# Batch items behind both score products, residual tiles in the last quads' steps, the shared weights split during attention, and VectorE's block turn reading the value products' bank

### What does this kernel compute?

```python
def attn(x):                                     # x: 8 x 512 x 256
    q, k, v = (split_heads(x @ w + b, 16) for w, b in qkv)   # 16 heads
    scores = einsum('bhsd,bhtd->bhst', q, k) * 0.25
    scores = where(causal, -inf, scores)
    out = einsum('bhst,bhtd->bhsd', softmax(scores), v)
    return merge_heads(out) @ w_o + b_o
x = layernorm(x + attn(x))
swiglu = lambda h, w1, w2, w3: silu(h @ w1.T) * (h @ w3.T) @ w2.T
p, sel = top_1(sigmoid(clip(x @ router_w.T + routing_bias, -50, 50)))
switched = p * swiglu(x, ew1[sel], ew2[sel], ew3[sel])
total = clip(0.5 + p + 1e-8, 0.5, 2.0)
x = layernorm(x + 0.5 / total * swiglu(x, sw1, sw2, sw3) + switched / total)
```

### What does the change do?

In a step, both score products and the exponentials now come ahead of an item. VectorE turns the value products straight from their bank, behind the step's maximum and its part of the item; ScalarE's copy is gone, and the next value products wait for the turn. The first batches are turned in the middle of the projection of the batch before, not two ahead. The stacks' rows of ones are filled by four memsets of all partitions instead of eight of 32. The drain has 20 steps, and each from the second on carries a step of the residual tiles (19, before 6). The first eight tiles turn their normed rows in bank 7, the later ones in banks 4 and 5; logits start at tile step 15, two tiles a step. GpSimd splits the shared weights in 16 pieces, two a quad in quads 24 to 31, loaded in quads 22 and 23, instead of beside the residual tiles. The shared network's first group of rows is split during the residual tiles, its first two chunks are multiplied in their last steps, and the low part of the second group is made ahead of the choice of experts. Buffers move so that these can live at once.

```diff
-        O_COPY, O_SPLIT, O_DEN, O_SCALE, O_BACK = (S_LAG + n for n in (9, 10, 11, 12, 14))
+        O_SPLIT, O_DEN, O_SCALE, O_BACK = (S_LAG + n for n in (9, 10, 11, 13))
...
+            return 2 * ((2 * s + 1) % 3 if s < UNITS else 2 * (s % 2))
         def unit(s, lag=0):
...
+        LOGITS_FROM, X1_ALONE = 15, 8
+        def x1_bank(T):
+            return 4 + T % 2 if T >= X1_ALONE else 7
         def tile_step(body, s):
-            body(lambda lag: s - lag if 0 <= s - lag < TT else None)
-        def tile_rounds(body):
+            body(lambda lag, n=TT: s - lag if 0 <= s - lag < n else None)
+        def logits_by(s):
+            return min(2 * max(s + 1 - LOGITS_FROM, 0), max(s - LOGIT_LAG + 1, 0))
+        def tile_rounds(body, then=None):
             for s in range(len(FIRST_STEPS), TT + LOGIT_LAG):
                 tile_step(body, s)
...
-        ITEM_BANK, SHARED_AT = 7, 23
+        ITEM_BANK, SHARED_AT = 7, 22
         item_steps = {U + step + ITEM_PERIOD * (b - LATE - 1): (b, i) for b in range(LATE + 1, B)
                       for i, step in enumerate(ITEM_STEPS)}
...
+            turn(0)
             for b in range(LATE):
-                turn(b)
-            for b in range(LATE):
-                project(b)
-                if b + 2 <= LATE:
-                    turn(b + 2)
+                project(b, turn)
...
+        FIRST_STEPS = range(UNITS + 1, STEPS)
         def rounds(body, residual=None):
...
+            def split_shared(i):
+                a, b = (n * SLOT // CUTS for n in (i % CUTS, i % CUTS + 1))
+                high, low = w_split[:, a:b], w_split[:, SLOT + a:SLOT + b]
+                if i == 0:
+                    pool.wait_ge(shared_in, 16 * CUTS)
+                if i == CUTS:
+                    pool.wait_ge(split_step, 1)
+                if i < CUTS:
+                    some = pool.tensor_tensor(high, raw_shared[:, a:b], zeros[:, 0:1].broadcast_to([P, b - a]), ALU.add)
+                else:
+                    some = pool.tensor_tensor(low, raw_shared[:, a:b], high.bitcast(F32), ALU.subtract)
+                if i == CUTS - 1:
+                    some.then_inc(split_step, 1)
+                if i == 2 * CUTS - 1:
+                    some.then_inc(split_done, 1)
...
-                if s % U == 0 and SHARED_AT <= s // U < SHARED_AT + CUTS // 2:
-                    for i in range(2):
-                        load_shared(2 * (s // U - SHARED_AT) + i)
+                if s % U == 0 and SHARED_AT <= s // U < SHARED_AT + 2:
+                    for i in range(CUTS // 2):
+                        load_shared(CUTS // 2 * (s // U - SHARED_AT) + i)
+                turn, r = divmod(s - (SHARED_AT + 2) * U, U)
+                if 0 <= turn < CUTS and r in (0, 2):
+                    split_shared(2 * turn + r // 2)
...
             rounds(step, residual)
-            def split_shared(i):
-                a, b = (n * SLOT // CUTS for n in (i % CUTS, i % CUTS + 1))
-                high, low = w_split[:, a:b], w_split[:, SLOT + a:SLOT + b]
-                if i == 0:
-                    pool.wait_ge(shared_in, 16 * CUTS)
-                    pool.wait_ge(o_normed, QUADS)
-                    for n in range(2):
-                        pool.wait_ge(att_in[B - 1][n], 16 * QH * NQ // 2)
-                if i == CUTS:
-                    pool.wait_ge(split_step, 1)
-                if i < CUTS:
-                    some = pool.tensor_tensor(high, raw_shared[:, a:b], zeros[:, 0:1].broadcast_to([P, b - a]), ALU.add)
-                else:
-                    some = pool.tensor_tensor(low, raw_shared[:, a:b], high.bitcast(F32), ALU.subtract)
-                if i == CUTS - 1:
-                    some.then_inc(split_step, 1)
-                if i == 2 * CUTS - 1:
-                    some.then_inc(split_done, 1)
-            def rest(at):
-                residual(at)
-                if (T := at(LOW_LAG)) is not None and T >= LOGIT_LAG:
-                    n = TT - LOGIT_LAG
-                    for i in range((T - LOGIT_LAG) * 2 * CUTS // n, (T - LOGIT_LAG + 1) * 2 * CUTS // n):
-                        split_shared(i)
-            tile_rounds(rest)
+            tile_rounds(residual)
...
+            def split_group(g):
+                wait(act, s_gate, CH * g)
+                for k in range(KD):
+                    act.activation(sx_hi[:, k].rearrange("p (t n) -> p t n", t=NT), x1T[:, g * NT:(g + 1) * NT, k], ACT.Copy
+                                   ).then_inc(sx_high, 1)
+            def split_tails():
+                act.wait_ge(split_done, 1)
+                for low in range(2):
+                    both = w_split[:, low * SLOT:low * SLOT + UPW].bitcast(F32).rearrange("p (k a i) -> p k a i", k=KD, a=2)
+                    act.activation(w_tail[:, low], both[:, :, :, I - LAST:I], ACT.Copy).then_inc(tail_copied, 1)
             def residual(at):
-                if at(0) == 0:
-                    act.wait_ge(v_ready, QUADS)
                 if (T := at(STD_LAG)) is not None:
                     r = T % RING
...
+                    act.activation(x1T[:, T], ps[:, x1_bank(T), 0:D].rearrange("p (k n) -> p k n", k=KD), ACT.Copy
                                    ).then_inc(x1T_copied, 1)
+                if at(0) == TT // 2:
+                    act.wait_ge(x1T_copied, NT)
+                    split_group(0)
+                if at(0) == TT // 2 + NT:
+                    split_tails()
...
                     act.activation(m_rows[:], ps[0:NPART * QH * NT, 7, 0:P], ACT.Copy).then_inc(m_copied, 1)
+                if gu := unit(s, S_LAG):
+                    g, u = gu
+                    j, r, n = S_UNITS[u]
+                    w = S - j * P
+                    act.wait_ge(scored, U * g + u + 1)
+                    wait(act, pv_done, NT * (g - 1) + j + 1 if g else 0)
+                    dst = probs[j].rearrange("p (f r) n -> p f r n", f=2)[:, :, r:r + n].rearrange("p f r n -> p f (r n)")
+                    act.activation(dst, ps[:, s_slot(s):s_slot(s) + 2, 0:n * w], ACT.Exp, scale=SCALE).then_inc(exped, 1)
                 if (n := late_piece(s)) is not None and n < 4:
                     high_part(LATE, n, LATE_BANKS[n])
...
                     elif i < KD + 4:
                         high_part(b, i - KD, ITEM_BANK)
-                if (g := quad_at(s, O_COPY)) is not None:
-                    act.wait_ge(pv_done, NT * (g + 1))
-                    wait(act, o_split, g)
-                    act.activation(o_sb, ps[:, 6], ACT.Copy).then_inc(o_copied, 1)
-                if gu := unit(s, S_LAG):
...
             for q in range(NQ):
-                for f in range(2):
-                    some = v.memset(k_st[q][HALF * f + HALF // 2:HALF * (f + 1)].bitcast(F32), 1.0)
-                some.then_inc(ones_rows, 1)
+                v.memset(k_st[q].bitcast(F32), 1.0).then_inc(ones_rows, 1)
             for k in range(KD):
...
+            def low_group(g):
+                for k in range(KD):
+                    v.wait_ge(sx_high, KD * g + k + 1)
+                    v.tensor_tensor(sx_lo[:, k].rearrange("p (t n) -> p t n", t=NT), x1T[:, g * NT:(g + 1) * NT, k],
+                                    sx_hi[:, k].bitcast(F32).rearrange("p (t n) -> p t n", t=NT), ALU.subtract
+                                    ).then_inc(sx_low, 1)
...
-                    v.wait_ge(v_ready, QUADS)
+                if at(0) == TT // 2 + 1:
+                    low_group(0)
                 if (T := at(STD_LAG)) is not None:
                     st = stats[T % RING]
...
                         keep_v(b, i - KD - 4, ITEM_BANK)
+                if (g := quad_at(s, O_BACK)) is not None:
+                    v.wait_ge(o_scaled, g + 1)
+                    if g >= 2:
+                        v.wait_ge(att_in[(g - 2) // NQ][g % 2], 16 * QH * ((g - 2) % NQ // 2 + 1))
+                    v.transpose(o_norm[g % 2], o_rows).then_inc(o_normed, 1)
+                if (g := quad_at(s, O_SPLIT)) is not None:
+                    v.wait_ge(pv_done, NT * (g + 1))
+                    wait(v, o_normed, g)
+                    v.transpose(o_rows, ps[:, 6]).then_inc(o_split, 1)
+                if (g := quad_at(s, O_DEN)) is not None:
+                    v.wait_ge(o_split, g + 1)
+                    wait(v, o_scaled, g)
+                    v.reciprocal(rden[:], o_rows.rearrange("p (n r) -> p n r", r=32)[:, :, DH]).then_inc(den_turned, 1)
...
+                if g > 1:
+                    low_group(g)
                 for c in range(CH):
                     shared_chunk(g, c)
                     if g and c == 3:
                         add_shared(g - 1)
                 if g == 0:
+                    low_group(1)
                     choose_expert()
...
                     pe.wait_ge(wqkv_low, KD)
                 pe.wait_ge(xT_low, KD * (b + 1))
                 for m in range(4):
+                    if m == 2:
+                        turn(b + 1)
...
```

(156 more changed lines are left out.)

12 lines of the change are left out of this document (4 added, 8 removed).

### Where does the old version spend its time?

How to read it: one execution, slowest core, us unless ns; L and a number is a source line. 1 busy time by engine, 2 the same in 40 slices (tenths; PEclk the granted TensorE clock), 3 DMA queues, 4 the chain that set the end, 5 groups by cost and what they waited for, 6 DMA issues and landing times.

```text
span 928.5 us, 19170 instructions
## 1 busy us (share of the span) xinstructions
PE 853.2 (92%) x6675; PEld 663.3 (71%) x6675; DVE 580.9 (63%) x1120; ACT 516.2 (56%) x786; POOL 455.7 (49%) x696
## 2 busy tenths in 40 slices
PE   5999898989899999889879999999899999999993
PEld 4765555555555445479768888888799999999992
DVE  6766767777777888467464455444366665656552
ACT  3335655555556666778623333333277777777761
POOL 4123434343435554669206678311647366169751
PEclk9979999999999999999799999999999999999997
DMA  5755454646354754200002324101432243111330
GB/s 201 230 185 181 141 187 128 207 127 206 105 193 138 207 163 130 59 12 2 1 1 91 102 86 160 51 24 40 154 133 90 87 143 123 55 36 56 131 97 8
DMA packets 65434, 103.88 MB, mean 112 GB/s; under 512 B 11197, under 2 KB 44222, under 8 KB 64448
## 3 DMA queue, kind: packets, MB, share of 16 engines
q1 hardware_dynamic: 58800, 72.22, 25.9%
q0 software_dynamic: 6544, 30.45, 9.3%
HBM read 58.51 MB, written 40.18 MB: 106 GB/s over the span
## 4 chain that ended last, share of the span: by engine, by line
PE 71%; DVE 14%; issue 4%; SPq 4%; ACT 2%; POOL 2%; DMA 1%; POOLq 0%; ACTq 0%; DVEq 0%
PE ps L1472 15%; PE ps L1404 12%; DVE negmax L981 6%; PE ps L1186 5%; PE ps L1347 4%; PE ps L1332 4%; PE ps L1286 3%; PE ps L1194 3%; PE ps L1482 3%; PE ps L1483 3%; PE ps L1457 3%; PE ps L1485 2%; DVE negmax L983 2%; PE ps L1428 2%; PE ps L1427 2%
## 5 line engine op out<-in xcount | busy, mean ns | idle before, releaser
L816 ACT ACTIVATE arena<-ps 128x1024 f32<-128x1024 f32 (+1 forms) x192 | 166.3, 882 | 79.9 <-PE ps L1332 78.4
L981 DVE TENSOR_REDUCE negmax<-ps 128x2 f32<-128x768 f32 (+1 forms) x128 | 138.2, 1082 | 52.9 <-PE ps L1291 52.5
L1472 PE MATMUL ps<-w_split,xh 128*128 x456 | 124.8, 381 | 0.4 <-issue 0.4
L623 POOL TENSOR_TENSOR idle<-zeros 128x1 f32<-128x1 f32 x128 | 24.7, 193 | 183.5 <-ACT arena L816 183.2
L1404 PE MATMUL ps<-sx_hi,w_split 128*128 128x512 f32 x320 | 102.4, 402 | 9.9 <-DVE sx_lo L1075 9.9
L1332 PE MATMUL ps<-q_st,k_st 50*128 50x256 f32 (+3 forms) x512 | 92.3, 387 | 14.2 <-DVE negmax L981 10.7
L1286 PE MATMUL ps<-k_st,q_st 48*128 48x256 f32 (+3 forms) x512 | 97.3, 391 | 0.7 <-DVE negmax L981 0.4
L1472 PEld LDWEIGHTS ps<-w_split,xh 128*128 128x128 f32 x456 | 82.4, 188 | 13.3 <-issue 0.9
L1286 PEld LDWEIGHTS ps<-k_st,q_st 48*128 48x128 f32 x512 | 51.1, 187 | 57.0 <-ACT arena L816 26.3
L1347 PE MATMUL ps<-arena 128*32 128x512 f32 (+3 forms) x1024 | 89.6, 445 | 2.1 <-ACT arena L807 0.4
L625 POOL TENSOR_SCALAR_AFFINE_SELECT arena<-arena 128x512 f32<-128x512 f32 x128 | 81.2, 634 | 0.1
(11 more groups left out here) (177 smaller groups left out, 2074.0 us busy)
## 6 DMA issues: line engine op xcount, KB each, us to landing
qk_parts<-parts SPq DMA_DIRECT2D x32, 512.0 KB, 3.6
raw<-in_w_sets POOLq DMA_DIRECT2D x7, 2176.0 KB, 9.2
q_st<-qk_parts SPq DMA_DIRECT2D x64, 128.0 KB, 2.5
k_st<-qk_parts SPq DMA_DIRECT2D x64, 128.0 KB, 2.7
arena<-rows_rest SPq DMA_DIRECT2D x38, 129.0 KB, 2.1
arena<-rows_in SPq DMA_DIRECT2D x38, 128.0 KB, 2.2
arena<-in_x SPq DMA_DIRECT2D x8, 512.0 KB, 4.6
q_st<-qk_parts SPq DMA_DIRECT2D x64, 64.0 KB, 2.5
```

The lines of the kernel that those rows point to most:

```text
L816: act.activation(dst, ps[:, s_slot(s):s_slot(s) + 2, 0:n * w], ACT.Exp, scale=SCALE).then_inc(exped, 1)
L981: v.tensor_reduce(nm[:, :, r, i:i + 1], src, AX_X, ALU.max, negate=True).then_inc(max_found, 1)
L1472: mm = pe.matmul(up_banks[:, a:b], xp[:, k], w_split[:, bass.ds(at + low + k * UP + a, b - a)], start=k == 0 and i == 0, stop=k == KD - 1 ...
```

### How long did it take before?

| what | before |
|---|---|
| median of 3 runs | 929.78 us (926.56 to 949.12) |
| profiled execution | 930.25 us, span 928.5 us |
| TensorE (PE) busy | 853.2 us, 92% of the span |
| VectorE (DVE) busy | 580.9 us, 63% |
| ScalarE (ACT) busy | 516.2 us, 56% |
| GpSimd (POOL) busy | 455.7 us, 49% |

### Did it help?

The edit cost 0.93% of the run time.

The change made the kernel slower: 939.51 us (median of 20 runs) against 929.42 us (20 runs), a ratio of 1.0093 with a 95% interval of 1.007 to 1.0116. The forecast had been 900 us. The profiled execution has a span of 934.8 us against 928.5 us.

The account below looks back on a forecast made before the run. TensorE was taken to set the pace. Start 4 + attention 8 + drain and residual tiles 12 + ranking 6 = 30 us less, so 900 us, 884 to 914 in 8 cases of 10.

Parts of the forecast that it names:

- Drain and residual tiles: 380 to 460 us: thirteen more tiles, no GpSimd weight split between low parts and two shared chunks fill TensorE's idle time, 12 us.
- the last reason given for them: Residual tiles: GpSimd no longer splits weights between its low parts at 434 to 441 us, part of 12 us.
- Start: Kernel start: four full-height memsets instead of eight on VectorE cost half, 4.7 us less, perhaps 4 once loads bound it.
- Attention: Attention stage: TensorE idles 8%, about 25 us; direct bank reads and scores ahead of items give 8 us back.
- the reason named first: Attention: reading the bank directly removes VectorE's 20.8 us behind ScalarE's copy and TensorE's 10.7 us waiting for row maxima.
- the second reason: Attention: scores ahead of items let ScalarE and VectorE work through an item's 1.6 us; no separate gain given.
- Ranking: 480.7 to 486.9 us: low rows made first, two chunks fill TensorE's wait, 5 us, and 1 for the clock.
- The way to the other side: Attention: value products lose 0.7 us in 32 quads, GpSimd's 16 split pieces delay masks; 22 + 21 us, about 943 us.

### Why was the prediction wrong?

**The main cause.** The kernel became slower because nineteen steps of the residual tiles, laid among the last exponentials, make ScalarE change its function table twice in each of seven of these steps: Exp for the scores, Sqrt for the layer norm. The trace after has 15 table loads of 1.28 us between 374 and 408 us, where the kernel before had one. With the Sqrt of the first seven tiles replaced by an Identity (which needs no other table than Exp's here), and nothing else changed, the kernel took 923.9 instead of 939.5 us and the span fell by 15.3 us; with 14 such loads, and the seven one-column Sqrts that call for them, added to the kernel before, it took 950.4 instead of 929.4 us. This alone turns a faster kernel into a slower one: without it, the change is faster than before (0.9938).

The Trainium skill has the rule, in "ScalarE: Activation LUTs", section "Table sets: the hidden batching unit": "Batch activation calls by set, not by function", with exp followed by sqrt as a case of two loads. The trace agrees. The same page of the Trainium skill, in the section "What ACT_TABLE_LOAD costs", gives about 1283 ns for a load and about 2.66 us for a whole switch, a drain included. The load is 1283 ns here too, but the switch costs less and the measurement decides: at each of the 15 loads in the drain ScalarE stands still for 0.02 us ahead of the load and 0.01 us behind it, and the 19.9 us that the 14 added loads and seven small Sqrts cost are little more than their own 19.4 us.

**The second cause.** The forecast took the low clock (0.91 and 0.74 in two stretches of before) for a loss that filled time would give back. It got worse. In the drain the granted clock went to 0.50, the 1.2 GHz level, while TensorE waited for ScalarE. Behind the drain it stood at 0.50 from 426 to 448 us with TensorE busy all the while. The kernel before had 1.00 in such a stretch. The difference that runs tested is the order of the router logits (four small matmuls a tile): held back to tile step 15 and then made for two tiles a step. With six tiles in the drain and the paired logits the kernel took 922.4 us, 30 us of it at 0.51; with the same matmuls, but the logits of one tile a step from the start, 912.6 us, and only 7 us of this stage at 0.50. That is some 10 us by the two profiled executions and the medians, but the intervals of the two ratios overlap (0.9793 to 0.9962 and 0.9779 to 0.9832), and one of the four executions with paired logits was as fast (911.9 us) as those without. So the pairing goes with the long low stretch in all four profiled executions that have it; that it is the cause is likely, and its price is not settled. Why the clock falls at all at that place, for three to ten us even with one tile a step and in the kernel before, stays open. In seven of the eight traces a pause of TensorE of 1.0 to 1.8 us ended less than 3 us ahead of the fall; in the one with six tiles and paired logits there was none over 0.35 us in the 8 us ahead of it.

**Drain and residual tiles: forecast 12 us less, measured 27.7 us more.** This is the step that failed. It holds from the last row maximum to the end of the first shared group's up products: 90.4 us before, 118.1 us after. The forecast summed TensorE's idle time (8.8 us from 380 to 460 us) and its low clock, and took both for room that thirteen more tiles and two shared chunks would fill. The runs took that stretch apart:

- The term that was missing is ScalarE's own list. ScalarE was already busy for 16.2 of the 20 us from 380 to 400 us, and the table load behind the last Exp (396.1 us) stood in the chain of before. Without the 14 loads the stretch takes 102.2 us, 15.9 us less.
- The logits' new order was described with the change and given no price. With six tiles and paired logits the stretch takes 104.2 us, with six tiles and the logits in step 92.5 us.
- The idle 8.8 us were not there to be filled. Without the loads, nine tiles in the drain made it 12.6 us longer, 1.4 us a tile, which is what a tile takes alone (158 matmuls in 20 us, 12 a tile, are 1.5 us).
- The two chunks of the shared network in the last tile steps, priced as fill, moved a wait behind themselves: they used to cover the table loads for Sigmoid and Silu, and with them gone ahead TensorE stands there for 5.3 us instead of 2.1 us. Without the early chunks (and without the seven Sqrts) the kernel took 919.5 us, with them 923.9 us (ratios 0.9903 and 0.9938, whose intervals overlap): no gain, and a cost that isn't clear of noise.

The 92.5 us, with no table load among the exponentials and the logits in step, are still 2.0 us more than before. So nothing is left of the 12 us; that GpSimd no longer splits weights between its low parts, the last reason given for them, has no gain of its own in any trace, and no run took it apart.

**Start: forecast 4 us, measured 2.1 us.** The mechanism was right, the size was not: with half the memsets VectorE is done early, and the chain goes through the load of the projection's weights, which lands at 7.2 us.

**Attention: forecast 8 us, measured 10.1 us.** The number is near, but the reason named first is not where the gain lies. VectorE's wait for ScalarE's copy, 20.8 us in 14 waits, is gone, yet TensorE's wait for the row maximum, which this was to remove, is 10.8 us where it was 10.7 us. By the traces TensorE's idle time fell by 7.6 us (29.0 to 21.4 us); what is missing from it are its waits for VectorE inside the items (6.8 us in 9 waits before, none after), which fits the second reason, both score products ahead of an item. The other 2.5 us are less busy time for the same products (317.2 to 314.8 us, at a mean clock of 0.99 instead of 0.98), for which there was no term. No run took these pieces apart, so the split is argued from the traces, and that the sum came out near 8 us is partly luck.

**Ranking: forecast 6 us, measured 6.2 us.** The second group's first chunk now follows the ranking matmuls at once, at 496.15 us, where it waited from 480.7 to 486.9 us in the kernel before: mechanism and size were right. Behind this point the kernel gained another 3.0 us, for which the forecast had no term and the runs no explanation.

**The way to the other side that was named did not happen.** It was that the value products wait 0.7 us for the turn in each of 32 quads and that GpSimd's split pieces delay the masks, 22 and 21 us, for a time of about 943 us. The value products wait for VectorE's turn 11 times and 2.3 us in all, and attention with GpSimd's split pieces in its last eight quads still ended 12.2 us early. That 943 us lies near the 939.5 us measured is an accident. The forecast gave 16 chances in 100 to a time within 2% of before, where a kernel 0.9% slower lies, but it did not look for the loss on ScalarE.

### What carries over to other kernels?

When work moves between stages, list for every engine which functions and tables the two stages use, and not only how much idle time the busiest engine has: here 14 table loads of 1.28 us took back 15.3 of the 18.4 us that start, attention and ranking had gained, and the lists of instructions of both stages showed it ahead of time. An idle share of TensorE in a drain can be the length of a chain and not room: here one tile in the drain cost as much as one behind it. Look at the granted clock over stretches in which TensorE is busy throughout as well: putting small matmuls together in another order went with a loss of some 10 us, in most executions, without a wait that shows.

### What did the runs show of the hardware?

TensorE was held at its lower level for 20 to 30 us while it was busy throughout, in the profiled execution of every kernel with the paired logits (424 to 448 us after, 412 to 432 us without the seven Sqrts, 411 to 438 us without the early chunks as well, 404 to 435 us with six tiles), and came back 4 to 7 us after the logits were down to one tile a step. With one tile a step the low stretch at that place was 3 us (kernel before), 7 us and 10 us long.

A load of ScalarE's function table took 1.28 us in every case, and where its input was there the next activation started 0.01 us behind it. A Sqrt of 0.20 us put between two exponentials therefore cost two loads, 2.8 us of ScalarE in all.

A turn in 32 x 32 blocks of 128 x 512 words took VectorE 0.71 us from the matmul bank and 0.71 us from the working memory to which ScalarE's copy had gone (32 turns each), so that leaving out the copy cost VectorE nothing.
